# Keys of a cross attention projected by tiles of 128 keys with the weights moving, quantised by rows and turned by float32 transposes

### What is the reference?

```python
def _fq_sym(x, axis):
    s = jnp.max(jnp.abs(x), axis=axis, keepdims=True) / 127.0
    s = jnp.maximum(s, 1e-08)
    q = jnp.clip(jnp.round(x / s), -127.0, 127.0) * s
    return x + jax.lax.stop_gradient(q - x)

kv = (cond @ Wkv + bkv).reshape(1, -1, 2, H, hd)   # cond: 12808 x 512, Wkv: 512 x 1024, H = 16, hd = 32
k, v = (kv[:, :, 0], kv[:, :, 1])
k = jnp.transpose(k, (0, 2, 1, 3))
k = _fq_sym(k, axis=-1)                            # one scale for each key and head (32 values)
v = _fq_sym(v, axis=2)                             # one scale for each column, over all keys
attn = jnp.einsum('bhqd,bhkd->bhqk', q, k)
```

### What was edited?

Keys are now projected as the values are: for each tile of 128 keys the context tile is stationary and 512 columns of weights move, so keys come out with keys on the partitions. VectorE adds the bias out of PSUM, finds the 16 scales of each row, multiplies by their inverses and rounds; GpSimd multiplies by the scales; TensorE turns the tile by four float32 transposes of 128x128 two events later; ScalarE copies the result out of PSUM into a buffer of four tiles, which is stored as before. The weights of the keys are now loaded and split first, those of the values after them. The high and low parts of the context are kept in three buffers of one tile, before in two of four tiles. One PSUM bank (4) goes to the transposes, so the first scores of the second layer use banks 0 and 1 in its place. The diff, cut (left out are mainly the allocation of buffers and semaphores, and the order of the first loads):

```diff
@@ -236,18 +236,16 @@
 
 
     LG, GT = 2, 4
-    AHEAD = 2
+    LAG, AHEAD = 2, 2
     FIRST = 3
     EVENTS = KT + 4
-    RAW = 3
-    KB = 6
-    BLOCK_AT, LAST_AT = (0, 1, 2, 3), (0, 0, 1, 2)
+    SPLITS, RAW = 3, 3
     W_AT = 4 * ND * BANK
     LOADS, GROUPS = -(-KT // LG), -(-KT // GT)
...
     def sync(self, sp, j):
         GT, LG, v_d = self.GT, self.LG, self.env.v_d
@@ -364,18 +332,20 @@
                 sp.dma_start(v_d[:, :, g * GT:(g + 1) * GT, :].rearrange("a p t d -> p a t d"), self.vt[g % 2][:]).then_inc(self.v_stored[g % 2], 16)
             else:
                 sp.dma_start(v_d[:, 0:KR, KT - 1, :].rearrange("a p d -> p a d"), self.vt[g % 2][0:KR, :, 0, :]).then_inc(self.v_stored[g % 2], 16)
-        for i, g, b in self.blocks_at(j - 2):
-            sp.wait_ge(self.kd_ready, i + 1)
+        t = j - self.LAG
+        if 0 <= t < KT and t == self.group(t // GT)[-1]:
+            g = t // GT
+            sp.wait_ge(self.kT_ready, t + 1)
             w, r, half, at = self.width(g), g // 4, g % 2, g % 4 // 2 * BANK
-            for n in range(2):
-                sp.dma_start(self.env.k_d[2 * b + n, r, half, :, at:at + w],
-                             self.kb[i % self.KB][n * 2 * HD:(n + 1) * 2 * HD, 0:w]).then_inc(self.k_stored[i % self.KB], 16)
+            for b in range(ND):
+                for n in range(2):
+                    sp.dma_start(self.env.k_d[2 * b + n, r, half, :, at:at + w],
+                                 self.kt[n * 2 * HD:(n + 1) * 2 * HD, g % 2, b, 0:w]).then_inc(self.k_stored[g % 2], 16)
...
@@ -383,83 +353,75 @@
 
 
 
-    def project_values(self, j):
-
-        g, cols = j // self.GT, self.in_group(j)
-        hi, lo, bank = self.c_hi[g % 2], self.c_lo[g % 2], self.vbank[j % 2]
+    def project(self, j, bank, side):
+
+        hi, lo, f = self.c_hi[j % self.SPLITS], self.c_lo[j % self.SPLITS], slice(side * D, (side + 1) * D)
         for c in range(ND):
             for m, (a, b) in enumerate(((hi, self.w_hi), (hi, self.w_lo), (lo, self.w_hi))):
                 if j == 0 and m == 0:
-                    self.env.nc.tensor.wait_ge(self.wv_ready, c + 1)
-                last = self.env.nc.tensor.matmul(bank[0:self.rows(j), :], a[:, c, cols], b[:, c, D:2 * D], start=c == 0 and m == 0, stop=c == ND - 1 and m == 2)
+                    self.env.nc.tensor.wait_ge((self.wk_ready, self.wv_ready)[side], c + 1)
+                last = self.env.nc.tensor.matmul(bank, a[:, c, :], b[:, c, f], start=c == 0 and m == 0, stop=c == ND - 1 and m == 2)
         return last
 
-    def project_keys(self, i, g, b):
-
-        hi, lo, w = self.c_hi[g % 2], self.c_lo[g % 2], self.padded(g)
-        for c in range(ND):
-            for m, (a, x) in enumerate(((self.w_hi, hi), (self.w_lo, hi), (self.w_hi, lo))):
-                if i == 0 and m == 0:
-                    self.env.nc.tensor.wait_ge(self.wk_ready, c + 1)
-                last = self.env.nc.tensor.matmul(self.kbank[i % 2][:, 0:w], a[:, c, b * P:(b + 1) * P], x[:, c, 0:w], start=c == 0 and m == 0, stop=c == ND - 1 and m == 2)
-        return last
-
     def tensor(self, pe, j):
+        nc, ident = self.env.nc, self.env.ident
         if j < KT:
             pe.wait_ge(self.lo_made, j + 1)
             if j >= 2:
+                pe.wait_ge(self.k_used, j - 1)
+            self.project(j, self.kbank[j % 2], 0).then_inc(self.k_full, 1)
+        t = j - self.LAG
+        if 0 <= t < KT:
+            pe.wait_ge(self.kd_ready, t + 1)
+            if t >= 1:
+                pe.wait_ge(self.kT_ready, t)
+            n = self.rows(t)
+            for g in range(ND):
+                last = nc.tensor.transpose(self.kTbank[:, g * P:g * P + n], self.kn[t % 3][0:n, g * P:(g + 1) * P], ident[0:n, 0:n])
+            last.then_inc(self.kT_full, 1)
+        if j < KT:
+            if j >= 2:
                 pe.wait_ge(self.v_ready, j - 1)
-            self.project_values(j).then_inc(self.v_full, 1)
-        for i, g, b in self.blocks_at(j):
-            if i >= 2:
-                pe.wait_ge(self.k_out, i - 1)
-            self.project_keys(i, g, b).then_inc(self.k_full, 1)
+            self.project(j, self.vbank[j % 2], 1).then_inc(self.v_full, 1)
 
 
...
     def scalar_split(self, act, t):
-        n, g, k = t // self.LG, t // self.GT, self.rows(t)
-        act.wait_ge(self.raw_loaded[n % self.RAW], 16 * (n // self.RAW + 1))
-        if t % self.GT == 0 and g >= 2:
-            act.wait_ge(self.k_full, self.place[(g - 2, ND - 1)] + 1)
-        self.env.nc.scalar.copy(self.c_hi[g % 2][:, :, self.in_group(t)], self.raw[n % self.RAW][:, :, self.in_load(t)]).then_inc(self.hi_made, 1)
+        g = t // self.LG
+        act.wait_ge(self.raw_loaded[g % self.RAW], 16 * (g // self.RAW + 1))
+        if t >= self.SPLITS:
+            act.wait_ge(self.v_full, t - self.SPLITS + 1)
+        n = self.rows(t)
...
     def scalar(self, act, j):
         nc = self.env.nc
-        for i, g, b in self.blocks_at(j):
-            if i == 0:
-                act.wait_ge(self.k_bias_loaded, 16 * ND)
-            act.wait_ge(self.k_full, i + 1)
-            if i >= self.KB:
-                act.wait_ge(self.k_stored[i % self.KB], 32 * (i // self.KB))
-            nc.scalar.activation(self.kb[i % self.KB][:, 0:self.padded(g)], self.kbank[i % 2][:, 0:self.padded(g)], ACT.Identity,
-                                 bias=self.bk[:, b:b + 1]).then_inc(self.k_out, 1)
         if self.FIRST <= j + self.AHEAD < KT:
             self.scalar_split(act, j + self.AHEAD)
-        for i, g, b in self.blocks_at(j - 1):
-            kb = self.kb[i % self.KB][:, 0:self.padded(g)]
-            act.wait_ge(self.kn_ready, i + 1)
-            nc.scalar.activation(kb, kb, ACT.Copy, bias=MAGIC).then_inc(self.k_rounded, 1)
-            act.wait_ge(self.k_rounded, 2 * i + 1)
-            nc.scalar.activation(kb, kb, ACT.Copy, bias=-MAGIC).then_inc(self.k_rounded, 1)
+        t = j - self.LAG
+        if 0 <= t < KT:
+            g, n = t // self.GT, self.rows(t)
+            if t % self.GT == 0 and g >= 2:
+                act.wait_ge(self.k_stored[g % 2], 2 * ND * 16 * (g // 2))
+            act.wait_ge(self.kT_full, t + 1)
+            nc.scalar.copy(self.kt[:, g % 2, :, self.in_group(t)], self.kTbank.rearrange("p (g k) -> p g k", g=ND)[:, :, 0:n]).then_inc(self.kT_ready, 1)
 
...
@@ -469,11 +431,11 @@
         nc = self.env.nc
         if self.FIRST <= j + self.AHEAD < KT:
             self.gpsimd_split(pool, j + self.AHEAD)
-        for i, g, b in self.blocks_at(j - 1):
-            w = self.padded(g)
-            pool.wait_ge(self.k_rounded, 2 * (i + 1))
-            nc.gpsimd.tensor_tensor(self.kb[i % self.KB][:, 0:w], self.kb[i % self.KB][:, 0:w], self.over_scale[i % 2][:, 0:w], ALU.mult).then_inc(self.kd_ready, 1)
-
+        if j < KT:
+            n = self.rows(j)
+            heads = self.kn[j % 3][0:n, :].rearrange("p (h d) -> p h d", h=H)
+            pool.wait_ge(self.kn_ready, j + 1)
...
-    def vector_keys(self, dve, i, g):
-
+        for side, ready in enumerate((self.wk_ready, self.wv_ready)):
+            f = slice(side * D, (side + 1) * D)
+            for c in range(ND):
+                dve.wait_ge(self.w_hi_ready, side * ND + c + 1)
+                nc.vector.tensor_tensor(self.w_lo[:, c, f], self.w_raw[:, c, f], self.w_hi[:, c, f].bitcast(F32), ALU.subtract).then_inc(ready, 1)
...
+    def vector(self, dve, j):
         nc, st = self.env.nc, self.st
-        w = self.padded(g)
-        kb, n = self.kb[i % self.KB][:, 0:w], w // HD
-        scale, inv = self.ks[i % 2][:, 0, 0:n], self.ks[i % 2][:, 1, 0:n]
-        over_inv, over_scale = self.over_inv[:, 0:w], self.over_scale[i % 2][:, 0:w]
-        dve.wait_ge(self.k_out, i + 1)
-        st(nc.vector.tensor_reduce(scale, kb.rearrange("p (n k) -> p n k", k=HD), X, ALU.max, apply_absolute_value=True, apply_transpose=True))
-        st(nc.vector.tensor_scalar(scale, scale, 1.0 / 127.0, 1e-8, ALU.mult, ALU.max))
-        st(nc.vector.reciprocal(inv, scale))
-        if i >= 1:
-            dve.wait_ge(self.kn_ready, i)
-        nc.vector.transpose(over_inv, repeat(inv.rearrange("p (n a) -> p n a", a=1), 2, HD)).then_inc(self.step, 1)
-        st.n += 1
-        if i >= 2:
-            dve.wait_ge(self.kd_ready, i - 1)
-        st(nc.vector.transpose(over_scale, repeat(scale.rearrange("p (n a) -> p n a", a=1), 2, HD)))
-        nc.vector.tensor_tensor(kb, kb, over_inv, ALU.mult).then_inc(self.kn_ready, 1)
-
-    def vector(self, dve, j):
-        nc = self.env.nc
         if j == 0:
             dve.wait_ge(self.bias_loaded, 16)
-        for i, g, b in self.blocks_at(j - 1):
-            self.vector_keys(dve, i, g)
         t = j - 1
         if 0 <= t < KT and t == self.group(t // self.GT)[-1]:
 
             g, n, k = t // self.GT, self.rows(t), len(self.group(t // self.GT))
             dve.wait_ge(self.v_ready, t + 1)
             dve.wait_ge(self.v_maxed, g + 1)
-            if self.keys_before(j):
```

(109 more changed lines are left out.)

13 lines of the change are left out of this document (2 added, 11 removed).

### What does the profiler show before the change?

How to read it: one execution, slowest core, us unless ns; L and a number is a source line. 1 busy time by engine, 2 the same in 40 slices (tenths; PEclk the granted TensorE clock), 3 DMA queues, 4 the chain that set the end, 5 groups by cost and what they waited for, 6 DMA issues and landing times. The chain is left out here.

```text
span 1315.2 us, 17518 instructions; the slowest of 8 cores (1289.0 to 1315.2 us)
## 1 busy us (share of the span) xinstructions
PE 1187.0 (90%) x6343; PEld 762.0 (58%) x6343; DVE 953.4 (72%) x1737; ACT 527.9 (40%) x833; POOL 421.3 (32%) x359
## 2 busy tenths in 40 slices
PE   6999999999989998997999999969999967978657
PEld 4675665765756876656755566724555542456522
DVE  4686686785876986559876567878999953688831
ACT  3252243432422342323333234317999964610011
POOL 2242333332432342213323233115666631332100
PEclk8999999999988887999899999979999998977769
DMA  9979959967745436223499964548888788893000
GB/s 264 274 225 266 263 182 279 286 177 220 211 151 164 121 106 208 68 72 96 115 310 307 292 200 140 152 143 291 282 291 278 227 277 274 283 296 106 1 5 5
DMA packets 154470, 259.99 MB, mean 198 GB/s; under 512 B 17736, under 2 KB 78280, under 8 KB 154256
## 3 DMA queue, kind: packets, MB, share of 16 engines
q1 hardware_dynamic: 133936, 207.04, 52.2%
q10 hardware_dynamic: 20448, 51.83, 12.7%
HBM read 206.24 MB, written 52.59 MB: 197 GB/s over the span
## 5 line engine op out<-in xcount | busy, mean ns | idle before, releaser
L461 POOL TENSOR_TENSOR kv_ctxT_lo<-kv_ctxT,kv_ctxT_hi 128x512 fp32r<-128x512 f32 (+1 forms) x101 | 130.2, 1289 | 510.4 <-ACT kv_ctxT_hi L425 510.4
L444 ACT ACTIVATE kv_keys<-banks,kv_k_bias 128x512 f32<-128x512 f32 (+1 forms) x104 | 69.8, 671 | 400.5 <-PE banks L404 389.5
L394 PE MATMUL banks<-kv_w_hi,kv_ctxT_hi 128*128 128x512 f32 x404 | 175.2, 434 | 12.0 <-POOL kv_ctxT_lo L461 7.3
L394 PE MATMUL banks<-kv_w_lo,kv_ctxT_hi 128*128 128x512 f32 x404 | 165.0, 408 | 0.0
L394 PE MATMUL banks<-kv_w_hi,kv_ctxT_lo 128*128 128x512 f32 x404 | 164.0, 406 | 0.0
L404 PE MATMUL banks<-kv_ctxT_hi,kv_w_lo 128*128 128x512 f32 (+1 forms) x416 | 163.3, 393 | 0.0
L404 PE MATMUL banks<-kv_ctxT_hi,kv_w_hi 128*128 128x512 f32 (+1 forms) x416 | 163.2, 392 | 0.0
L404 PE MATMUL banks<-kv_ctxT_lo,kv_w_hi 128*128 128x512 f32 (+1 forms) x416 | 163.2, 393 | 0.0
L475 POOL TENSOR_TENSOR kv_keys<-kv_keys,kv_over_scale 128x512 f32<-128x512 f32 (+1 forms) x104 | 134.1, 1291 | 90.3 <-ACT kv_keys L453 90.3
L1572 PE MATMUL banks<-common 64*128 64x512 f32 (+1 forms) x416 | 121.3, 651 | 11.5 <-DVE common L1601 8.0
L394 PEld LDWEIGHTS banks<-kv_w_hi,kv_ctxT_hi 128*128 128x128 f32 x404 | 79.8, 197 | 68.7 <-issue 42.4
(11 more groups left out here) (402 smaller groups left out, 2039.9 us busy)
## 6 DMA issues: line engine op xcount, KB each, us to landing
kv_ctxT<-ctxT SPq DMA_DIRECT2D x50, 512.0 KB, 8.4
v_d<-kv_values SPq DMA_DIRECT2D x25, 1024.0 KB, 6.0
k_d<-kv_keys SPq DMA_DIRECT2D x200, 128.0 KB, 5.7
common<-ctxT SPq DMA_DIRECT2D x24, 1024.0 KB, 12.4
common<-ctx ACTq DMA_DIRECT2D x48, 512.0 KB
common<-k_d SPq DMA_DIRECT2D x44, 512.0 KB, 5.2
ca_values<-v_d ACTq DMA_DIRECT2D x24, 544.0 KB, 5.4
common<-L_ffn_Wg SPq DMA_DIRECT2D x8, 1024.0 KB, 11.1
```

The costliest lines, as they stand in the source:

```text
L394: last = self.env.nc.tensor.matmul(bank[0:self.rows(j), :], a[:, c, cols], b[:, c, D:2 * D], start=c == 0 and m == 0, stop=c == ND - 1 and ...
L444: nc.scalar.activation(self.kb[i % self.KB][:, 0:self.padded(g)], self.kbank[i % 2][:, 0:self.padded(g)], ACT.Identity, bias=self.bk[:, b: ...
L461: self.env.nc.gpsimd.tensor_tensor(self.c_lo[g % 2][:, :, cols], self.raw[n % self.RAW][:, :, self.in_load(t)], self.c_hi[g % 2][:, :, col ...
```

### How fast was the old version?

| | |
|---|---|
| Time, median of 3 | 1327.09 us (1315.99 to 1334.2) |
| Profiled execution, its own time | 1316.94 us |
| Profiled execution, span of its slowest core (core 3) | 1315.2 us |
| Spans of the eight cores | 1289.0 to 1315.2 us |
| Mean granted TensorE clock of core 3 | 0.923 of full speed |
| Busy share of the span: TensorE, VectorE, ScalarE, GpSimd | 90%, 72%, 40%, 32% |
| Last key projection in the front starts at | 852.7 us |

### What was predicted before the run?

TensorE was taken to set the pace in the front. 1327 us, plus 51 for transposes at the mean clock and 2 for the start, less a few microseconds of filled idle time, gave 1377 us, between 1352 and 1400.

### Faster or slower?

New time over old: 1.0123, so slower.

| | before | after |
|---|---|---|
| median of 20 executions each | 1315.89 us (1306.57 to 1343.51) | 1331.3 us (1328.01 to 1412.11) |
| ratio of after to before | | 1.0123, 95% interval 1.0101 to 1.0146 |
| profiled execution, span of the slowest core | 1315.2 us | 1326.8 us |
| profiled execution, span of the least loaded core | 1289.0 us | 1314.2 us |
| mean granted clock of the slowest core | 0.923 | 0.945 |

The kernel is slower by 1.2%, where about 50 us, or 3.8%, were forecast.

A forecast was written before the change was run, and what follows sets the result against it.

The forecast's parts named there:

- The transposes' own time: On TensorE, in the front: four float32 transposes a tile at about 0.117 us each, 0.47 us a tile, 47 us over 101 tiles.
- What TensorE idles hides almost nothing: Cross attention: TensorE idles only 1.6 us in 100, so its idle time hides almost none of the added transposes.
- The rest of the change: VectorE stays where it is, below TensorE; ScalarE and GpSimd gain nothing larger; gains off the path; only the start adds 2 us.
- The 2 us named for the start: Kernel's start: may cost 2 us more, since the values' weights now arrive after the keys'.
- The clock: TensorE's transposes: the core's mean clock of 0.923 turns their 47 us into about 51 us.
- The starting point: Whole kernel before the change: the sum starts from 1327 us.
- The rival named in the forecast: Self attention and stage's start absorb transposes, lighter ScalarE and VectorE work ends waits: half the cost, about 1350 us; within 2%: 0.10.

### Why was the prediction wrong?

The main cause of the slowdown is the one forecast: four float32 transposes for each of 101 tiles, on the engine that sets the pace. With 300 of the 404 taken out the kernel took 1308 us in place of 1330.7 us, and the kernel before with 384 such transposes added took 1323.5 us (two executions) in place of 1302.3 us. The size was wrong: 1377 us were forecast and 1331.3 us measured, under the range of 1352 to 1400. These 46 us have three parts. The change was to cost 50 us net and costs 28 us where the cores keep their clock (1330.7 against 1302.3 us): 22 us. The 20 executions of before took 1315.9 and not 1302.3 us in the median, for which their clock is the likely reason, so that only 15 of the 28 us show: 13 us. And the forecast started from 1327 us: 11 us. (Core 7 below is a core that kept a clock near full in both traces; the front is the first 852 us before and 878 us after, where the keys are projected.)

- **The transposes' own time: nearly right.** Forecast were 0.47 us a tile and 47 us. The trace after shows 0.67 us from the first of the four to the second projection matmul behind them, 0.44 us more than the 0.23 us of one such matmul, so 44 us. A single transpose a tile added 0.11 us. Summed over the front of core 7, transposes and projections grew by 41.8 us. The forecast's 4 us more for the low clock did not come: the slowest core after stood at 0.945. The Trainium skill, "TensorE: Matmul & The Clock Gate", Part 4, gives, in a passage on bf16, about 275 ns for a transpose of 128x128 in one kernel's context; here a float32 one lasts 272 ns, close to it, but in a row each takes only 0.11 us of TensorE's time, and it is the row that is paid.

- **"What TensorE idles hides almost nothing": wrong, and the step that failed most.** It was read from a stretch in the cross attention, where TensorE is busy 98.37 us of 100. The front has 59.0 us of waits on a core that keeps its clock, and they lie elsewhere: in the 100 us from 400 us on, TensorE there is busy 87.14 us. The row of the slowest core hid part of this: 93.72 us at a clock of 0.80, with the wait ahead of the self attention (6.3 us) as its only one, where core 7 waited 12.9 us in the same stretch. Those waits are for other engines and for loads. TensorE with more work per tile comes later and waits less, and with less work it comes earlier and waits more. On core 7 the waits of the front fell by 13.8 us with the change and by 13.2 us with the transposes alone added to the old form, and rose by 12.6 us when 300 transposes were taken out. Against 41.8, 35.9 and 31.8 us of TensorE work that is a third to two fifths. In the kernel's time, 384 transposes added cost 21 us and 300 removed gave 22.7 us, 0.055 to 0.076 us a piece, not 0.11 us. Of the 22 us by which the net cost was forecast too high, these waits are the largest part.

- **The rest of the change: forecast at 2 us more, measured near neutral, out of parts that are not.** With only 104 transposes left the kernel took 1308 us, 5.7 us over the kernel before, about what 104 transposes cost at 0.055 to 0.076 us. The waits for GpSimd's split, for VectorE's additions and for the first scores fell from 29.4 to 5.2 us on core 7. Longer and new waits took part of that back, the one ahead of the self attention most: TensorE waited 14.2 us for its loads where it had waited 7.6 us. SyncE issues these loads behind the stores of the keys. The eight stores took 4.83 us, four before took 3.58 us; but ahead of them SyncE waited 11.4 us for ScalarE's copy of the turned tile, and ScalarE did that copy only behind the square root of the self attention, for which it waited 11.9 us. With the loads issued first and nothing else changed the kernel took 1320.3 us, 10.4 us less, and the wait was 1.07 us. The forecast had no term for the order of issue. The 2 us named for the start did not come: the first stretch took 32.5 us on core 7, before 31.7 us.

- **The clock: taken as fixed.** The forecast took the slowest core's mean clock of 0.923 to make 47 us into 51 us, and so held it fixed. The slowest core after had 0.945. In the kernel before, the granted clock was 0.81 on core 3 from 400 to 475 us with TensorE busy all the time, and 1.00 on core 0, with the same program, in the same stretch. The slowest core of before thus stood 26 us over its least loaded one, that of after 12.6 us. This is the likely reason why the medians are 15 us apart and the executions with every clock kept 28 us. Whether the change has a part in it was not shown.

- **The starting point.** The forecast added its 50 us to 1327 us, the median of three executions; over twenty it is 1315.89 us. Of the 46 us between forecast and measurement 11 us are this.

The rival named in the forecast was that waits, in the self attention and at the stage's start, absorb transposes while lighter ScalarE and VectorE work ends others, so that half the cost goes and 23 us are left. It was nearer: waits did shrink, though a third to two fifths of the gross price went and not half, and transposes added to the old form, with VectorE's work as it was, shortened them as much.

### What carries over to other kernels?

Price work added to the engine that sets the pace twice: gross, by the way across it in the timeline (0.44 us a tile here), and net, by a look at where that engine waits on a core that keeps its clock; here, with 59 us of waits over 852 us, a third or more of it was taken back. Read a busy share in more than one stretch and on more than the slowest core: here the slowest one, at a low clock, looked fuller than the others. And when a store comes to wait for something new, look at what stands behind it in the same issuing engine's order: the stores of the keys waited 11.4 us for a copy and took 4.83 us to issue, the loads stood behind both, and issuing them first was worth 10 us of the kernel's time.

### What did the runs show of the hardware that was not expected?

- The length of a transpose in the records says little of its price. The first matmul behind a transpose starts 0.03 us after it (212.46 to 212.49 us), and the second projection behind it only 0.31 us after the first, in place of 0.23 us: part of the transposes' time stands in the record of the next matmul.
- The clock of TensorE fell at these waits. In before, core 7, the granted clock was 1.00 from 480 to 485 us, 0.63 in the next 5 us, in which TensorE was idle, and 0.50, the lower of its two levels (1.2 GHz), from 490 to 495 us; the wait for the loads was 7.6 us, and the eight matmuls behind it took 6.52 us. In after it was 0.62, 0.50 and 0.52 in the three stretches of 5 us from 505 us on, around the wait of 14.2 us, and the eight took 5.25 us. With the loads issued first, and so a wait of 1.07 us, the clock stayed at 1.00 (2.4 GHz) and the eight took 3.65 us. So these waits cost 1.6 to 2.9 us more than their length.
- In the kernel after, core 7, SyncE took 0.58 us in the median for the issue of one store of keys (208 of them, the longest 2.8 us), and eight in a row ahead of the self attention took 4.83 us, in which nothing else was issued from there.
